# Expert gates as rows through device memory in an early-fusion block, last chunk of 336 tokens

### What does this kernel compute?

```python
logits = xf @ gate_w.T
affinity = jax.nn.sigmoid(logits)
_, sel = jax.lax.top_k(affinity + expert_bias, 3)
sel_aff = jnp.take_along_axis(affinity, sel, axis=1)
gating = sel_aff / (sel_aff.sum(axis=-1, keepdims=True) + 1e-09)
combined = jnp.einsum('td,efd->tef', xf, expert_gate_up)   # 16 experts, 2 x 128 wide
hidden = silu(combined[..., :128]) * combined[..., 128:]
expert_out = jnp.einsum('tef,edf->ted', hidden, expert_down)
out = shared_out + sum over the 3 selected of gating * expert_out
```

### What was edited?

The normalised gates of chunks 1 to 5 are transposed as they are (16 rows, fp32), copied to SBUF, written to a scratch in device memory, and come back one expert at a time as a 1 x 384 row read to all 128 partitions, into a ring of 8 SBUF buffers. VectorE's gate product reads the ring instead of PSUM there, and the `select` matmul stays for chunk 0 only. The last chunk computes 336 columns instead of 384. Routing steps and gate transposes move by a round or two, and the cleared part of `gateT` shrinks to one chunk.

```diff
+LAST_CHUNK = T0 + TXT_TOKENS - (CHUNKS - 1) * CHUNK
-GATE_STEPS = {10: 1, 12: 2, 15: 3, 16: 4, 17: 5}
+GATE_STEPS = {9: 1, 10: 3, 14: 2, 15: 4, 16: 5}
+RING = 8
+def columns(c):
+    return LAST_CHUNK if isinstance(c, int) and c == ROUNDS - 1 else CHUNK
...
+        gate_dram = nc.dram_tensor("gate_rows", (E, (CHUNKS - 1) * CHUNK), F32, kind="Internal").ap()
+        gate_ring = [ctxT[:, k * CHUNK:(k + 1) * CHUNK] if k < in_ctx else
+                     after_probs[:, (k - in_ctx) * CHUNK:(k - in_ctx + 1) * CHUNK] for k in range(RING)]
...
+            def send_gate(n, e):
+                sp.wait_ge(hg_sb, n * (E + 1) + (e - RING + 2) if e >= RING else (n - 1) * (E + 1) + (e + RING + 2))
+                cols = slice((n - 1) * CHUNK, n * CHUNK) if isinstance(n, int) else bass.ds(n * CHUNK - CHUNK, CHUNK)
+                sp.dma_start(gate_ring[e % RING], gate_dram[e:e + 1, cols].broadcast_to([P, CHUNK])
+                             ).then_inc(s_ring[e % RING], 16)
...
-                    nc.gpsimd.memset(gateT[:].bitcast(F32), 0.0).then_inc(s_zero, 1)
+                    nc.gpsimd.memset(gateT[:, 0:CHUNK].bitcast(F32), 0.0).then_inc(s_zero, 1)
...
-                    nc.gpsimd.tensor_tensor(hg_lo[:, r % 2, :], hg_t[:, r % 2, :], hg_hi[:, r % 2, :].bitcast(F32),
+                    n = columns(c)
+                    nc.gpsimd.tensor_tensor(hg_lo[:, r % 2, 0:n], hg_t[:, r % 2, 0:n], hg_hi[:, r % 2, 0:n].bitcast(F32),
                                             ALU.subtract).then_inc(hglo_sb, 1)
...
+            def keep_gates(n):
+                s = slice((n - 1) * CHUNK, n * CHUNK)
+                act.wait_ge(gT_sb, GATE_ORDER.index(n) + 2)
+                act.dma_start(gate_dram[:, s], gate_rows[:, s]).then_inc(s_grow_first if n == 1 else s_grow, 16)
...
-                    if e < E:
+                    if first and 1 <= r <= E:
                         if r >= 2:
                             pe.wait_ge(hg_sb, c * ROUND + (r - 1))
-                        nc.tensor.matmul(ps[:, 4 + r % 2, 0:CHUNK], select[:, e, :], gateT[:, tok],
+                        nc.tensor.matmul(ps[:, 4 + r % 2, 0:n], select[:, e, :], gateT[:, tok],
                                          start=True, stop=True).then_inc(gb_psum, 1)
...
-                        dve.wait_ge(gb_psum, c * (2 * E) + (r - r // (E + 1)))
+                        q = r // (E + 1) * E + r % (E + 1) - 1 - E
+                        if q < 0:
+                            dve.wait_ge(gb_psum, r)
+                            gate = ps[:, 4 + r % 2, 0:CHUNK]
+                        else:
+                            dve.wait_ge(s_ring[q % RING], c * (16 * (2 * E // RING)) + 16 * (q // RING + 1))
+                            gate = gate_ring[q % RING]
                         dve.wait_ge(su_sb, c * ROUND + (r + 1))
                         if r >= 2:
                             dve.wait_ge(hglo_sb, c * ROUND + (r - 1))
-                        nc.vector.tensor_tensor(hg_t[:, r % 2, :], su_t[:, r % 2, :],
-                                                ps[:, 4 + r % 2, 0:CHUNK], ALU.mult).then_inc(hg_sb, 1)
+                        nc.vector.tensor_tensor(hg_t[:, r % 2, 0:n], su_t[:, r % 2, 0:n],
+                                                gate[:, 0:n], ALU.mult).then_inc(hg_sb, 1)
```

More of the change, by code:

```diff
@@ L80 @@
 LATE_BANKS = {3: 3, 4: 4, 5: 5}
-ROUTE_STEPS = {**{r: [(1, r - 1)] for r in range(1, 9)}, 9: [(2, 0)], 10: [(2, 1)], 11: [(2, 2), (2, 3)], 12: [(2, 4)],
-               13: [(2, 5), (2, 6)], 14: [(2, 7)]}
-GATE_STEPS = {10: 1, 12: 2, 15: 3, 16: 4, 17: 5}
+ROUTE_STEPS = {**{r: [(1, r - 1)] for r in range(1, 8)}, 8: [(2, 0)], 9: [(2, 1)], 10: [(2, 2), (2, 3)], 11: [(2, 4)],
+               12: [(2, 5), (2, 6)]}
+GATE_STEPS = {9: 1, 10: 3, 14: 2, 15: 4, 16: 5}
+GATE_ORDER = list(GATE_STEPS.values())
+RING = 8
 TXT_SPARE = {9: (8, 2, 2), 10: (10, 2, 2)}
@@ L291, in build @@
         place = sb("place", [P, TILES, 8], U32)
+        gate_rows = v_all[:].rearrange("p b d -> p (b d)")[0:E, 0:(CHUNKS - 1) * CHUNK]
+        gate_dram = nc.dram_tensor("gate_rows", (E, (CHUNKS - 1) * CHUNK), F32, kind="Internal").ap()
+        after_probs = probsT[:].rearrange("p a b k -> p (a b k)")
+        in_ctx = COLS // CHUNK
+        gate_ring = [ctxT[:, k * CHUNK:(k + 1) * CHUNK] if k < in_ctx else
+                     after_probs[:, (k - in_ctx) * CHUNK:(k - in_ctx + 1) * CHUNK] for k in range(RING)]
         slots = qT[:].rearrange("p (k s t) -> p k s t", k=3, s=2)
@@ L361, in build @@
         hglo_sb = sem("hglo_sb")
+        s_grow, s_grow_first = sem("s_grow"), sem("s_grow_first")
+        s_ring = [sem(f"s_ring{k}") for k in range(RING)]
         s_wqkv, s_wo, s_w1, s_w2 = sem("s_wqkv"), sem("s_wo"), sem("s_w1"), sem("s_w2")
@@ L777, in _, with store_chunk @@
                              ).then_inc(s_expert[e % STAGE], 16)
[L778 to L781, removed]
+            def send_gate(n, e):
[3 more added lines that the diff above has]
+                             ).then_inc(s_ring[e % RING], 16)
+            def store_chunk(n):
+                sp.wait_ge(final_sb, n + 2)
+                sp.dma_start(out[n * CHUNK:(n + 1) * CHUNK, :].rearrange("(t p) d -> p t d", p=P),
+                             x_tok[:, n * CHUNK_TILES:(n + 1) * CHUNK_TILES, :]).then_inc(s_out, 16)
+            for n in range(1, CHUNKS):
+                if n == 1:
+                    sp.wait_ge(s_grow_first, 16)
+                if n == 2:
+                    sp.wait_ge(s_grow, 16 * (CHUNKS - 2))
+                for e in range(E):
+                    send_gate(n, e)
+                    if e == 12:
+                        store_chunk(n - 1)
+            store_chunk(CHUNKS - 1)
             sp.wait_ge(s_out, 16 * CHUNKS)
@@ L1081, in _, with take_first_gates, take_gates @@
             nc.scalar.activation(table_carrier[:], eps_t[0:1, 0:1], ACT.Silu)
[L1082 to L1085, removed]
+            def take_first_gates():
+                act.wait_ge(gT_psum, 1)
+                nc.scalar.activation(gateT[0:2 * E, 0:CHUNK], ps[0:2 * E, GATE_BANK, 0:CHUNK], ACT.Copy
+                                     ).then_inc(gT_sb, 1)
+            def take_gates(n):
+                act.wait_ge(gT_psum, GATE_ORDER.index(n) + 2)
+                nc.scalar.activation(gate_rows[:, (n - 1) * CHUNK:n * CHUNK], ps[0:E, GATE_BANK, 0:CHUNK], ACT.Copy
+                                     ).then_inc(gT_sb, 1)
+            def keep_gates(n):
+                s = slice((n - 1) * CHUNK, n * CHUNK)
+                act.wait_ge(gT_sb, GATE_ORDER.index(n) + 2)
+                act.dma_start(gate_dram[:, s], gate_rows[:, s]).then_inc(s_grow_first if n == 1 else s_grow, 16)
             def expert_act(c, r):
+                n = columns(c)
                 if taken(c, r):
@@ L1091, in expert_act @@
                         act.wait_ge(su_sb, c * ROUND + (r - 1))
-                    nc.scalar.activation(silu_t[:, r % 2, :], ps[:, r % 2, 0:CHUNK], ACT.Silu).then_inc(silu_sb, 1)
+                    nc.scalar.activation(silu_t[:, r % 2, 0:n], ps[:, r % 2, 0:n], ACT.Silu).then_inc(silu_sb, 1)
                     if isinstance(c, int) and c == 0 and r == 1:
-                        take_gates(0)
+                        take_first_gates()
                 if r >= 1 and taken(c, r - 1):
@@ L1099, in expert_act @@
                         act.wait_ge(d_psum, c * ROUND + (j - 1))
-                    nc.scalar.activation(hg_hi[:, j % 2, :], hg_t[:, j % 2, :], ACT.Copy).then_inc(hghi_sb, 1)
+                    nc.scalar.activation(hg_hi[:, j % 2, 0:n], hg_t[:, j % 2, 0:n], ACT.Copy).then_inc(hghi_sb, 1)
+                if isinstance(c, int) and c == 0 and r - 2 in GATE_STEPS:
+                    keep_gates(GATE_STEPS[r - 2])
                 if isinstance(c, int) and c == 0 and r - 1 in GATE_STEPS:
@@ L1331, in _, with transpose_gates @@
             logits(2)
[L1332 to L1337, removed]
+            def transpose_gates(n):
+                for k in range(CHUNK_TILES):
+                    r, at = ROUTE_TILES.index(n * CHUNK_TILES + k), slice(k * P, (k + 1) * P)
+                    if n == 0:
+                        last = nc.tensor.transpose(ps[0:2 * E, GATE_BANK, at], gates[:, r, :].bitcast(F32), ident)
+                    else:
+                        last = nc.tensor.transpose(ps[0:E, GATE_BANK, at], aff[:, r, :], ident)
                 last.then_inc(gT_psum, 1)
@@ L1354, in expert_pe @@
                 if taken(c, r):
-                    tok = slice((2 * c + k) * CHUNK, (2 * c + k + 1) * CHUNK) if isinstance(c, int) else \
+                    tok = slice((2 * c + k) * CHUNK, (2 * c + k) * CHUNK + n) if isinstance(c, int) else \
                         bass.ds(c * (2 * CHUNK) + k * CHUNK, CHUNK)
@@ L1360, in expert_pe @@
                         pe.wait_ge(aff_sb, len(ROUTE_PARTS))
-                    split_product(ps[:, r % 2, 0:CHUNK], 0, e, h_hi[:, tok], h_lo[:, tok]).then_inc(g_psum, 1)
```

(24 more changed lines are left out.)

### What did one profiled run look like?

The page is one execution under the profiler, slowest core; times in us unless marked ns, Lnnn a source line. Parts: engine busy times, 40 slices in busy tenths (PEclk is TensorE's granted clock), DMA queues, the critical chain, the costliest instruction groups (busy, mean ns, idle before and its releaser), DMA issues.

```text
span 630.2 us, 13978 instructions
## 1 busy us (share of the span) xinstructions
PE 553.0 (88%) x4892; PEld 450.2 (71%) x4892; DVE 417.6 (66%) x1143; ACT 283.2 (45%) x545; POOL 325.6 (52%) x350
## 2 busy tenths in 40 slices
PE   0589799997989899997959899957999999999996
PEld 0367577774867667775724576756989999999995
DVE  3767666684777757676682389875885666666663
ACT  3234353444435354444422466643555555555543
POOL 6566142932558243851550639854545555555553
PEclk9999899997999989998988999965999999999999
DMA  8100001000100001000010012100000000000000
GB/s 261 68 14 3 3 6 45 12 0 4 31 15 12 0 4 46 0 0 0 0 50 1 0 28 89 52 2 0 1 2 15 0 15 1 12 0 12 0 14 12
DMA packets 12037, 13.10 MB, mean 21 GB/s; under 512 B 2418, under 2 KB 10050, under 8 KB 11875
## 3 DMA queue, kind: packets, MB, share of 16 engines
q1 hardware_dynamic: 10242, 10.64, 5.7%
q10 hardware_dynamic: 1440, 1.40, 0.7%
q0 software_dynamic: 320, 0.63, 0.3%
HBM read 11.48 MB, written 1.18 MB: 20 GB/s over the span
## 4 chain that ended last, share of the span: by engine, by line
PE 67%; DVE 11%; issue 9%; POOL 8%; ACT 3%; POOLq 0%; DMA 0%; SPq 0%; DVEq 0%; ACTq 0%
PE ps L1344 8%; PE ps L1346 8%; PE ps L1345 8%; PE ps L1241 6%; PE ps L1210 5%; PE ps L475 5%; PE ps L502 3%; PE ps L519 3%; POOL k_exp L659 3%; PE ps L1372 2%; PE ps L493 2%; DVE x_norm L695 2%; POOL rstd L704 2%; PE ps L710 2%; PE ps L723 2%
## 5 line engine op out<-in xcount | busy, mean ns | idle before, releaser
L913 POOL TENSOR_TENSOR hg_lo<-qT,hg_hi 128x384 fp32r<-128x384 f32 x102 | 103.7, 1017 | 81.8 <-ACT hg_hi L1100 79.9
L659 POOL TENSOR_TENSOR k_exp<-kT,const 128x512 f32<-128x512 f32 x80 | 83.8, 1066 | 73.4 <-ACT kT L978 29.2
L1764 DVE TENSOR_TENSOR qT<-qT,ps 128x384 f32<-128x384 f32 x102 | 56.5, 554 | 55.1 <-ACT qT L1092 30.2
L1092 ACT ACTIVATE qT<-ps 128x384 f32<-128x384 f32 x102 | 50.1, 492 | 82.3 <-PE ps L1346 82.3
L1344 PE MATMUL ps<-h_hi,w_lo 128*128 (+1 forms) x204 | 70.6, 346 | 0.0
L1346 PE MATMUL ps<-h_lo,w_hi 128*128 (+1 forms) x204 | 69.5, 341 | 0.0
L1345 PE MATMUL ps<-h_hi,w_hi 128*128 (+1 forms) x204 | 69.3, 340 | 0.0
L591 ACT ACTIVATE probsT<-ps 128x512 f32<-128x512 f32 (+2 forms) x58 | 37.4, 645 | 59.3 <-PE ps L502 49.1
L702 POOL TENSOR_TENSOR veps<-mv,eps_t 128x3 f32<-128x3 f32 (+2 forms) x36 | 7.6, 210 | 106.8 <-DVE mv L688 106.7
L710 PE MATMUL ps<-const,x_norm 128*128 128x128 f32 x120 | 24.2, 329 | 42.7 <-DVE x_norm L695 41.8
L1774 DVE TENSOR_TENSOR qT<-qT,ps 128x384 f32<-128x384 f32 x96 | 53.2, 555 | 10.4 <-PE ps L1372 1.3
(11 more groups left out here) (198 smaller groups left out, 1246.5 us busy)
## 6 DMA issues: line engine op xcount, KB each, us to landing
w_stage<-in_w_exp SPq DMA_DIRECT2D x17, 192.0 KB, 2.5
w_t<-in_w SPq DMA_DIRECT2D x8, 256.0 KB, 2.7
out_tokens<-x_tok SPq DMA_DIRECT2D x6, 192.0 KB, 2.1
patches<-in_patches SPq DMA_DIRECT2D x1, 1024.0 KB, 9.8
w_qkv_t<-in_w_qkv SPq DMA_DIRECT2D x4, 192.0 KB, 2.3
row<-in_row SPq DMA_DIRECT2D x4, 192.0 KB, 3.2
x_norm<-in_pos SPq DMA_DIRECT2D x1, 576.0 KB, 9.8
masks<-in_masks SPq DMA_DIRECT2D x1, 348.5 KB, 6.2
```

The source lines that it names most:

```text
L659: nc.gpsimd.tensor_tensor(kview(b), kT[:, col:col + MAIN].unsqueeze(1).broadcast_to([P, NH, MAIN]), head_mask.unsqueeze(2).broadcast_to([P ...
L913: nc.gpsimd.tensor_tensor(hg_lo[:, r % 2, :], hg_t[:, r % 2, :], hg_hi[:, r % 2, :].bitcast(F32), ALU.subtract).then_inc(hglo_sb, 1)
L1764: nc.vector.tensor_tensor((hg_t if shared else su_t)[:, r % 2, :], silu_t[:, r % 2, :], ps[:, 2 + r % 2, 0:CHUNK], ALU.mult).then_inc(su_s ...
```

### How fast was the old version?

| what | value |
|---|---|
| median of 3 runs | 634.77 us |
| the profiled execution, its own time | 632.25 us |
| its span in the trace | 630.2 us |
| TensorE busy | 553.0 us (88%) |
| VectorE busy | 417.6 us (66%) |
| ScalarE busy | 283.2 us (45%) |
| GpSimd busy | 325.6 us (52%) |
| mean granted TensorE clock | 0.958 |

### What was predicted before the run?

TensorE sets the pace before; after, a VectorE and GpSimd loop was to add 20 to 30 us over 68 rounds, the last chunk about 1.5, routing and shorter columns returning about 1.5. Forecast 656 us, range 640 to 668.

### Did it help?

Change in run time: +1.8%.

The kernel takes 644.89 us after the change (median of 4 runs, 643.92 to 645.54) against 633.94 us before (median of 4 runs, 632.06 to 635.05): the ratio is 1.0175, with a 95% interval of 1.0144 to 1.0205. That is slower, clear of noise; whether it is slower by 2% the interval leaves open. The profiled execution took 643.92 us and spans 642.1 us.

What follows compares the result with a forecast made beforehand.

Steps and rivals of the forecast that it cites:

- The gate product waits for the subtraction's end: Expert loop: VectorE's gate product, with both inputs in SBUF, waits for GpSimd's subtraction, adding 0.42 to 0.56 us after it.
- A loop across rounds of 2.06 to 2.20 us: Expert loop: product, high part, subtraction, next product; rounds 0.295 to 0.435 us longer, 20 to 30 us over 68.
- The last chunk adds about 1.5 us: Last chunk: near 1.85 us a round by its seven eighths, adding about 1.5 us to the kernel.
- Lighter routing gives back: Routing: its lighter work, together with the shorter last columns, gives back about 1.5 us.
- The row transfers cost nothing: Transfers of gate rows into the ring: with eight buffers of lead, priced at nothing.
- Without the block it would end near 627 us, because a chain of 3.47 us for two rounds keeps most of the 13.8 us: Expert loop if VectorE and GpSimd do not block each other: chain limits the gain, last chunk saves 3.5 us; faster 0.10.

### Why the direction and the mechanism held, and the slowdown was half of what was forecast

**The main cause.** VectorE's gate product (silu x up times the gate) got its second input from SBUF, and in that form it and GpSimd's subtraction for the low part hold each other up. The product that comes second takes 1.17 us instead of 0.56, the subtraction that comes second 1.35 instead of 1.02, and a round of chunks 1 to 4 goes from 1.765 to 1.925 us: 10.84 us over 68 rounds, where the medians are 10.95 us apart (633.94 to 644.89). With the operand alone put back into PSUM, the transfers still running and the 80 matmuls still gone, the kernel took 626.56 us. With the operand alone moved to SBUF in the kernel before, it took 649.09 us against 634.19. Chunks 1 to 4 took 120.05 us before, 117.33 without the gate matmuls but with the PSUM operand, 131.25 with the matmuls and the SBUF operand, and 130.89 after the change: the operand costs 11 to 14 us there, and with it in place the removed matmuls give back only 0.4.

**"The gate product waits for the subtraction's end"**: right where GpSimd starts first, as the traces and both of these runs show: after the change 44 of 64 products in chunks 1 to 4 start inside a subtraction, and each ends 0.41 or 0.42 us behind it. The prediction took it from two routing operations with SBUF inputs that collided with the same subtraction in the trace before. The Trainium skill, "SBUF — State Buffer", section "SBUF: two separate sides", says that a VectorE operation with two SBUF inputs and a GpSimd operation that reads SBUF contend for a shared port pair, and that whichever starts first holds it for the whole instruction. The trace agrees on who waits: 0.08 us of lead (557.71 against 557.79) decides it. On "whole instruction" it agrees only roughly: a full block of the subtraction from 557.79 to the product's end at 558.27 would have made it 1.02 + 0.48 = 1.50 us, and it took 1.35.

**"A loop across rounds of 2.06 to 2.20 us"**: this is the term that was mis-sized. The prediction added up gate product, high part, subtraction, next gate product. Its 2.06 us was right for a step in which GpSimd goes first (555.73 to 557.79), but it had GpSimd first in every round. The delayed product lets VectorE begin the next silu x up at once (557.08), so the next product starts 0.08 us ahead of the next subtraction and is not held; that subtraction takes 1.35 us and the one after follows on its heels, 1.34 us later. The third step takes 2.40 us, since ScalarE puts a late silu ahead of the high part. The mean of the three is 1.933 us, so each round cost 0.16 us more than before and not 0.295 to 0.435: 10.84 us instead of 20 to 30. The predicted 656 us was 11 too many for this reason, although it lay already near the low end of its own sum, which gives about 655 to 665. That the range held owes to its lower end of 640, which no term of the sum gives.

**"The last chunk adds about 1.5 us"**: it added nothing; it takes 29.07 us against 29.05. Its shorter columns are worth 2.6 us in the trace (31.68 us with 384 columns), and the collisions take them back.

**"Lighter routing gives back"**: chunk 0 takes 33.95 us against 34.00, so nothing measurable came of it. The shorter last columns, named with it, were already counted in the last chunk's term.

**"The row transfers cost nothing"**: right as far as the times can tell. Without the 80 transfers the kernel took 643.60 us (642.36 to 644.95) against 644.89 (643.92 to 645.54), and a round 1.912 us against 1.925, which is 0.9 us over 68 rounds.

**"Without the block it would end near 627 us, because a chain of 3.47 us for two rounds keeps most of the 13.8 us"**: right in the mechanism. The run with the PSUM operand measured 626.56 us, and two rounds of the chain silu, high part, subtraction, down product took 3.41 us. Of the 13.8 us of matmuls that the change takes from TensorE 11.0 lie in chunks 1 to 4, and only 2.7 came back there (120.05 to 117.33 us, a round of 1.765 to 1.725), since TensorE and the chain were nearly level before. The last chunk gave 3.1 us (29.05 to 25.93) where the prediction said 3.5. Together that is 5.8 us of the 7.6 between the medians (634.19 to 626.56); the rest is not placed, so to meet 627 within half a microsecond took some luck.

### What carries over to other kernels?

Before moving an operand from PSUM to SBUF, look at what GpSimd does at that moment: a free read can turn two engines that ran beside each other into two that take turns. When two engines take turns, work out who starts first in each of the next few rounds and not in one alone, since a delay may hand the next turn to the other. And price the removal of work on a busy engine by the chain that is next in line: here it lay within a few per cent (1.725 us a round against 1.765).

### What did the runs show of the hardware that was not expected?

An operation that comes second overlaps the first one by a little. All 44 gate products of chunks 1 to 4 that started inside a subtraction ended 0.41 or 0.42 us after it, not their own 0.56 us after. The 20 subtractions that started inside such a product took 0.14 to 0.16 us less than a full block would give. So in either order some 0.15 us of the later operation was not held up; what it does in that time was not tested.

With the operand in PSUM, sixty-eight rounds ran beside DMA traffic of 115 GB/s (502 to 532 us) with the same 1016 ns for GpSimd's subtraction and the same 555 ns for VectorE's product as beside 8 GB/s in the kernel before.
